# Ternary weight parts with a ScalarE sign, and other places for GpSimd's list and for low parts

### What is the reference?

```python
def ternarize_weights(w):
    gamma = jnp.mean(jnp.abs(w))
    return jnp.sign(jnp.round(w / (gamma + EPS))) * gamma

def bitlinear(x, w):                    # in the forward pass the straight-through terms cancel
    x_hat = absmax_quant(layer_norm(x)) # the clip touches only the largest entry of a row, by EPS
    return jnp.einsum('bsd,od->bso', x_hat, ternarize_weights(w))

def ffn(x):
    h = jax.nn.gelu(bitlinear(x, w_fc), approximate=False)
    return bitlinear(h, w_proj)

def attn(x):
    q, k, v = jnp.split(x @ W + b, 3, axis=-1)
    qn = q / jnp.linalg.norm(q, axis=1, keepdims=True)   # norms over the 2048 tokens
    kn = k / jnp.linalg.norm(k, axis=1, keepdims=True)
    return qn * jnp.sum(kn * v, axis=1, keepdims=True)

x = x + 0.5 * ffn(_layernorm(x))
x = x + attn(_layernorm(x))
x = x + 0.5 * ffn(_layernorm(x))
```

### What was edited?

It does four things. GpSimd's list gets another order: the two first chains of row statistics come before the wait for the second ternary part of `wp`, and in each tile the loads of x (and in tile 1 of W) come behind the first two chains; in tiles 6 and 10 the loads of W rows for the quadratic stage stand around the first chain. The low parts of `GH` move from steps 0 to 3 of the quadratic stage to steps 2 and 3. The statistics of tile 0's next rows are taken at steps 2 and 4, where they were taken at 4 and 10. And in three of the eight ternary parts (the last of `wf`, the last two of `wp`) ScalarE makes sign(w + threshold) as f16, at steps 6, 8 and 10 of tile 0, and one VectorE instruction takes the minimum of it and (above the upper threshold); the VectorE mask of those three parts is gone.

```diff
--- before.py
+++ after.py
@@ -146,6 +146,7 @@
         xT0 = qT
 
         q_tmp = muT[:].rearrange("p (r d) -> p r d", r=2)
+        sign16 = muT[:].bitcast(F16).rearrange("p (s d) -> p s d", d=D)
         GH = [region(a, 2048, F16).rearrange("p (h c d) -> p h c d", h=2, c=DC) for a in (4104, 2048)]
         q_rows = qT[:].rearrange("p k t -> p (k t)")[:, 0:2048].bitcast(F32)
         QW = [[q_rows[:, 0:D], q_rows[:, D:2 * D]], [Gacc[:, 0, :], Gacc[:, 1, :]]]
@@ -222,7 +223,7 @@
         total_ready = sem("total_ready")
         scal = sem("scalars_chain")
         thr_f = sem("thr_f")
-        low_ready = sem("mask_ready")
+        low_ready, sign_ready = sem("mask_ready"), sem("sign_ready")
         tern_f, tern_p = sem("tern_f"), sem("tern_p")
         tsum_ready, tsum_saved = sem("tsum_ready"), sem("tsum_saved")
 
@@ -482,24 +483,25 @@
 
             def tile(n, gram, nxt):
                 o, r = quad_of(n, 0)
+                if r == STEPS:
+                    load_row(o, 0, DC + 3, 8)
+                    load_row(o, 1, 2 * DC + 3, 9)
+                if n == 1:
+                    post(0)
+                elif gram:
+                    rows_A(n - 1, 0, 2)
+                if r == STEPS:
+                    load_row(o, 0, 0, 10)
+                    load_row(o, 1, 1, 12)
+                post(2 * n - 1)
+                if n == 1:
+                    for c in range(4):
+                        load_WT(c)
                 if n < NT - 2:
                     if n == NT - 4:
                         pool.wait_ge(u_lo, 8)
                     load_x(2 * (n + 2))
                     load_x(2 * (n + 2) + 1)
-                if n == 1:
-                    for c in range(4):
-                        load_WT(c)
-                if n == 1:
-                    post(0)
-                elif gram:
-                    rows_A(n - 1, 0, 2)
-                if r == STEPS:
-                    load_row(o, 0, DC + 3, 8)
-                    load_row(o, 1, 2 * DC + 3, 9)
-                    load_row(o, 0, 0, 10)
-                    load_row(o, 1, 1, 12)
-                post(2 * n - 1)
                 if r == 0:
                     pool.wait_ge(g_lo, DC * (o + 1))
                     load_row(o, 0, DC, 0)
@@ -537,11 +539,11 @@
             pool.wait_ge(s_wp[3], 16)
             load_x(2)
             load_x(3)
+            rows_F(1)
+            rows_F(2)
             pool.wait_ge(tern_p, 2)
             load_x(4)
             load_x(5)
-            rows_F(1)
-            rows_F(2)
             pool.wait_ge(tern_p, 4)
             nc.gpsimd.memset(hlA[:, 0, :, D:D + 2], 1.0).then_inc(one_set, 1)
             nc.gpsimd.memset(hlA[:, 1, :, D:D + 2], 0.0).then_inc(one_set, 1)
@@ -877,10 +879,10 @@
 
             def quad(o, r):
 
-                if 0 <= r < DC:
-                    if r == 0:
-                        act.wait_ge(gram_saved, DC * TPB * (o + 1))
-                    nc.scalar.activation(GH[o][:, 0, r, r * P:D], Gacc[:, r, r * P:D], ACT.Copy).then_inc(g_hi, 1)
+                if r == 0:
+                    act.wait_ge(gram_saved, DC * TPB * (o + 1))
+                for c in {0: (0,), 1: (1, 2), 2: (3,)}.get(r, ()):
+                    nc.scalar.activation(GH[o][:, 0, c, c * P:D], Gacc[:, c, c * P:D], ACT.Copy).then_inc(g_hi, 1)
                 if r == 5:
                     act.wait_ge(gt_ready, 2 * o + 1)
                     k = 0
@@ -945,6 +947,19 @@
                 wait(act, abs_act, sums_done[0])
                 nc.scalar.activation(view, src, ACT.Abs, accum_out=dst).then_inc(abs_act, 1)
                 sums_done[0] += 1
+
+            def sign(k):
+
+                if k > 0:
+                    act.wait_ge((tern_f, tern_p)[k - 1], (DC + 3, 3)[k - 1])
+                else:
+                    act.wait_ge(thr_p, 3)
+                j = min(k, 1)
+                view, src = sign16, wp_st[1][:, 4 * (k - 1):4 * k, :]
+                if k == 0:
+                    view = sign16.rearrange("p (h c) d -> p h c d", h=2)
+                    src = wf_st[:, :, 3 * D:4 * D].rearrange("p (h c) d -> p h c d", h=2)
+                nc.scalar.activation(view, src, ACT.Sign, bias=theta[:, j, 0:1]).then_inc(sign_ready, 1)
 
             def abs_sum_p(c):
                 act.wait_ge(s_wp[c], 16)
@@ -970,6 +985,8 @@
             def first(b):
                 if b == 0:
                     abs_sum_p(2)
+                if b in (6, 8, 10):
+                    sign((6, 8, 10).index(b))
 
 
             def scaled(b):
@@ -1161,9 +1178,9 @@
 
             def quad(o, r):
 
-                if 0 <= r < DC:
-                    dve.wait_ge(g_hi, DC * o + r + 1)
-                    V.tensor_tensor(GH[o][:, 1, r, r * P:D], Gacc[:, r, r * P:D], GH[o][:, 0, r, r * P:D],
+                for c in {2: (0,), 3: (1, 2, 3)}.get(r, ()):
+                    dve.wait_ge(g_hi, DC * o + c + 1)
+                    V.tensor_tensor(GH[o][:, 1, c, c * P:D], Gacc[:, c, c * P:D], GH[o][:, 0, c, c * P:D],
                                     ALU.subtract).then_inc(g_lo, 1)
                 if r == 0:
                     dve.wait_ge(mu_saved, DC * TPB * (o + 1))
@@ -1173,6 +1190,7 @@
                     V.scalar_tensor_tensor(mu16[:, :, 1], mu[:], 1.0 / MU, mu16[:, :, 0], ALU.mult, ALU.subtract
                                            ).then_inc(mu_split, 1)
                 if r == DC:
+                    dve.wait_ge(g_lo, DC * (o + 1))
                     for c in range(DC):
                         last = V.tensor_scalar(diag[o][0][:, c, :], id32[:], mu[:, c:c + 1], None, ALU.mult)
                     last.then_inc(mu_diag, 1)
@@ -1291,7 +1309,7 @@
             def next_rows(n, s, with_q):
 
                 K = 2 * n
-                if s == (4 if with_q or n == 0 else 2):
+                if s == (4 if with_q else 2):
                     stats_F(n, 0, with_q)
                 if s == 8:
                     row_F(K)
@@ -1299,7 +1317,7 @@
                     sum_rows(K)
                 if s in (10, 11, 12):
                     low_F(K, s - 10)
-                if s == (12 if with_q else 10):
+                if s == (12 if with_q else 4 if n == 0 else 10):
                     stats_F(n, 1, with_q)
 
             def make_blocks(q, part):
@@ -1400,13 +1418,21 @@
 
                 if pieces:
                     dve.wait_ge(*pieces[-1])
+                masks[0] += 1
                 V.tensor_scalar(low, src, theta[:, j, 1:2], None, ALU.is_lt).then_inc(low_ready, 1)
-                dve.wait_ge(low_ready, len(pieces) + 1)
+                dve.wait_ge(low_ready, masks[0])
                 V.scalar_tensor_tensor(dst, src, theta[:, j, 0:1], low, ALU.is_gt, ALU.subtract, saturate=False
                                        ).then_inc(done, 1)
                 pieces.append((done, sum(d is done for d, _ in pieces) + 1))
 
-            pieces = []
+            pieces, masks = [], [0]
+
+            def ternary_signed(k, src, dst, signs, done):
+
+                dve.wait_ge(sign_ready, k + 1)
+                V.scalar_tensor_tensor(dst, src, theta[:, min(k, 1), 0:1], signs, ALU.is_gt, ALU.min, saturate=False
+                                       ).then_inc(done, 1)
+                pieces.append((done, sum(d is done for d, _ in pieces) + 1))
 
             def ternary_f(a, w):
                 ternary(0, wf_st[:, :, a:a + w].rearrange("p (h c) d -> p h c d", h=2), wf_quarter(a // D),
@@ -1461,8 +1487,11 @@
 
                 if b == 0:
                     abs_sum_p(3)
-                if b in (3, 7):
-                    ternary_f((2 if b == 3 else 3) * D, D)
+                if b == 3:
+                    ternary_f(2 * D, D)
+                if b == 7:
+                    ternary_signed(0, wf_st[:, :, 3 * D:4 * D].rearrange("p (h c) d -> p h c d", h=2), wf_quarter(3),
+                                   sign16.rearrange("p (h c) d -> p h c d", h=2), tern_f)
                 if b == 1:
                     dve.wait_ge(total_ready, 2)
                     V.tensor_reduce(gam[:, 1:2], A[0][:, 0:4], AX.X, ALU.add).then_inc(scal, 1)
@@ -1473,8 +1502,11 @@
                                     ).then_inc(thr_p, 1)
                     V.scalar_tensor_tensor(cs[:], gam[:, 1:2], MEAN, cs[:], ALU.mult, ALU.mult).then_inc(thr_p, 1)
                     dve.wait_ge(thr_p, 3)
-                if b in (1, 5, 9, 11):
-                    ternary_p((1, 5, 9, 11).index(b))
+                if b in (1, 5):
+                    ternary_p((1, 5).index(b))
+                if b in (9, 11):
+                    i = (9, 11).index(b)
+                    ternary_signed(i + 1, wp_st[1][:, 4 * i:4 * i + 4, :], wp[:, 4 * (i + 2):4 * (i + 2) + 4, :], sign16, tern_p)
                 if b == 15:
                     dve.wait_ge(tsum_ready, 1)
                     V.tensor_copy(Tsum[:], HG[:]).then_inc(tsum_saved, 1)
```

### Where does the old version spend its time?

How to read it: one execution, slowest core, us unless ns; L and a number is a source line. 1 busy time by engine, 2 the same in 40 slices (tenths; PEclk the granted TensorE clock), 3 DMA queues, 4 the chain that set the end, 5 groups by cost and what they waited for, 6 DMA issues and landing times.

```text
span 1066.5 us, 16810 instructions
## 1 busy us (share of the span) xinstructions
PE 1029.5 (97%) x5204; PEld 485.7 (46%) x5204; DVE 777.8 (73%) x1362; ACT 742.9 (70%) x1634; POOL 434.4 (41%) x1124
## 2 busy tenths in 40 slices
PE   3998999999998999999999999999999999999997
PEld 1433454545454554454544545454444444444443
DVE  7988878787857666878778586668776767766644
ACT  6855868696868645778587585566777868766874
POOL 0258636363646437415354143434332334333311
PEclk9999999999999999999999999999999999999999
DMA  9569666569665547566647485765676777766754
GB/s 351 129 122 203 119 128 114 124 129 188 120 138 115 113 77 146 105 95 115 119 78 126 85 171 103 167 140 99 125 141 131 137 136 131 135 111 114 138 120 108
DMA packets 437001, 139.80 MB, mean 131 GB/s; under 512 B 425904, under 2 KB 425904, under 8 KB 436400
## 3 DMA queue, kind: packets, MB, share of 16 engines
q1 hardware_dynamic: 430848, 123.00, 61.0%
q0 software_dynamic: 4512, 15.73, 5.1%
q10 hardware_dynamic: 1552, 0.01, 0.1%
HBM read 25.17 MB, written 8.39 MB: 31 GB/s over the span
## 4 chain that ended last, share of the span: by engine, by line
PE 81%; DVE 6%; POOL 3%; issue 3%; ACT 3%; DMA 3%; SPq 0%; ACTq 0%; POOLq 0%; DVEq 0%
PE A L621 34%; PE H L570 17%; PE HY L570 9%; PE S L657 8%; PE HG L570 4%; PE S L638 3%; PE SQ L732 2%; PE SQ L638 1%; DMA scratch<-scratch 1%; DVE scratch L1099 1%; DVE SB L1403 1%; PE H L562 1%; PE SQ L744 1%; DVE wp L1405 1%; ACT scratch L875 1%
## 5 line engine op out<-in xcount | busy, mean ns | idle before, releaser
L621 PE MATMUL A<-wp,scratch 128*128 128x512 fp8e4 x1984 | 468.1, 379 | 0.1
L621 PEld LDWEIGHTS A<-wp,scratch 128*128 128x128 f16 x1984 | 193.9, 98 | 234.7 <-DMA scratch<-scratch 0.8
L1099 DVE SCALAR_TENSOR_TENSOR scratch<-scratch,kap 128x512 f16<-128x512 f32 x256 | 190.8, 746 | 107.1 <-ACT scratch L868 105.9
L570 PE MATMUL H<-wf,xT 128*128 128x512 fp8e4 x960 | 227.1, 379 | 4.0 <-DVE HG L1087 3.3
L868 ACT ACTIVATE scratch<-scratch,kap 128x512 f16<-128x512 f32 x256 | 184.7, 722 | 8.5 <-DMA scratch<-scratch 0.3
L875 ACT ACTIVATE scratch<-scratch 128x512 fp8e4<-128x512 f32 x256 | 157.4, 615 | 0.0
L570 PEld LDWEIGHTS H<-wf,xT 128*128 128x128 f16 x960 | 92.6, 98 | 114.2 <-DVE HG L1087 6.1
L461 POOL TENSOR_TENSOR g_half<-g_tot 128x8 f32<-128x8 f32 x32 | 8.4, 262 | 299.3 <-ACT scratch L875 299.2
L570 PE MATMUL HY<-wf,xT 128*128 128x512 fp8e4 x480 | 123.2, 379 | 0.0
L860 ACT ACTIVATE scratch<-scratch,hscale 128x512 f32<-128x512 f32 x60 | 43.3, 721 | 107.3 <-DVE scratch L1093 107.2
L860 ACT ACTIVATE scratch<-HY,hscale 128x512 f32<-128x512 f32 x60 | 41.0, 684 | 81.1 <-PE HY L570 81.1
(11 more groups left out here) (248 smaller groups left out, 1475.6 us busy)
## 6 DMA issues: line engine op xcount, KB each, us to landing
out<-X SPq DMA_DIRECT2D x32, 256.0 KB, 2.5
X<-x POOLq DMA_DIRECT2D x14, 512.0 KB, 5.2
X<-wfT SPq DMA_DIRECT2D x4, 1024.0 KB, 9.9
scratch<-scratch SPq DMA_TRANSPOSE x256, 3.2
qT<-WT POOLq DMA_DIRECT2D x12, 256.0 KB, 3.0
Gacc<-WT POOLq DMA_DIRECT2D x12, 256.0 KB, 3.7
X<-wpT SPq DMA_DIRECT2D x2, 1024.0 KB, 16.0
scratch<-wpT SPq DMA_DIRECT2D x2, 1024.0 KB, 16.5
```

Of the source, the lines that this page charges most:

```text
L570: last = nc.tensor.matmul(dst[:], xT_block(G // 2, rows, h, c), wf[:, G % 2, block, c, :], start=start and c == 0 and h == 0, stop=False, ...
L621: last = nc.tensor.matmul(A_of(u)[:], GT[:, Q % T_RING, 4 * h + f, :], wp[:, 4 * j + f, :], start=(first and f == 0 and h == 0), stop=(las ...
L1099: V.scalar_tensor_tensor(g[:, D:2 * D], gf[:, Q % G_RING, :], kap[:, 0:1], g[:, 0:D], ALU.mult, ALU.subtract).then_inc(lo_done, 1)
```

### How fast was the old version?

| | before |
|---|---|
| median of 3 runs | 1070.48 us (1069.92 to 1070.48) |
| profiled execution | 1068.32 us, span 1066.5 us |
| mean granted TensorE clock | 0.997 |
| busy: TensorE matmul | 1029.5 us (97%) |
| busy: VectorE | 777.8 us (73%) |
| busy: ScalarE | 742.9 us (70%) |
| busy: GpSimd | 434.4 us (41%) |
| TensorE idle before its first transposes | 15.0 us |

### What did the forecast say?

TensorE was taken to set the time, busy 1029.5 of 1066.5 us, with some 20 us of waits to win. Gains of 3.4 + 0.8 + 2.0 + 2.3 + 1.5 = 10.0 us gave 1060.5 us, between 1055.0 and 1066.0.

### Did it help?

The edit hardly moved the run time (-0.37%).

The changed kernel takes 1066.05 us (median of 5 runs, 1065.44 to 1067.96) against 1070.48 us before. The ratio is 0.9963, with a 95% interval of 0.9948 to 0.9978: faster by 4.4 us, less than half of the 10.0 us forecast, and 0.05 us above the upper end of the range. The profiled executions took 1065.69 us (span 1063.9) and 1068.32 us (span 1066.5), so the two traces differ by 2.6 us in span.

What follows compares the result with a forecast made beforehand.

Steps and rivals of the forecast that it cites:

- the term for the loads of W: Turn to tile 1: W loads issued later, behind two chains, save 2 of TensorE's 3.2 us transposing-DMA wait.
- the strongest way to end slower: Tile 1: later 3 MB of loads and ScalarE's signs hold up transposes and gelus, 1074 us; slower 0.03.
- The row statistics ahead of the load's wait: Tile 0: GpSimd's statistics put ahead of the wait for a ternary part save 2.0 + 1.4 = 3.4 us.
- the three signs: Tile 0: three masks given to ScalarE take 3.8 us from VectorE; 0.8 us of TensorE waits at tile 1 counted.
- The quadratic stage: Quadratic stage: moved low parts save 2.3 us for HG's late seed, earlier W row fetch 1.5 us at the reduction.
- VectorE's late seed of HG: Quadratic stage: TensorE loses 2.8 us to it; low parts at steps 2 and 3 save 2.3 us.
- the reduction that waits for a W row: Reduction at L1216: 2.6 us wait follows a late W row; fetching ahead of the first chain saves 1.5 us.

### Why was the prediction wrong?

**The main cause.** The change puts GpSimd's loads of W and x behind two of its chains of small operations, and there they collide with transposing DMAs that TensorE needs a few microseconds later. With the same loads cut to a quarter of their bytes and nothing moved, the changed kernel took 1055.5 us instead of 1066.05. That is 10.6 us, more than twice the 4.4 us that the change gained. In the trace of the changed kernel the waits for these transposes are 5.1 us in tile 1 with some 2.3 us of lower clock behind it, 2.2 us in tile 3 and 1.3 us in tile 5, 10.9 us together; 0.9 us of them, in tile 3, is still there with the short loads.

**The step that failed** is the term for the loads of W. The prediction took the 3.16 us wait for a transposing DMA, at 99.67 us in the kernel before, as something that the later place of the loads would mostly remove, and counted 2 us of gain, with the remark that the same bytes may hold up later transposes. The old wait did go, in full, but the bytes held up later transposes by 10.9 us in the trace, so the term was a loss where a gain was counted. The mechanism was seen: the prediction named it as the strongest way to end slower, at 1074 us. It stood beside the sum and not in it. A hint of its size was in the trace of before, in the queue of the transposes:

```profile
89.33 6.57 SPq L322 DMA_TRANSPOSE xT<-scratch  x1
```

This transpose was issued 2.7 us after the last of 3 MB of loads and held its queue for 6.57 us, where the next two for `xT`, at 99.12 and 102.73 us, held it for 1.30 and 1.51 us. The new place could be estimated from the same trace: two chains of 6.9 and 5.8 us, begun at 82.2 us where the loads stood, end at about 95 us, less the 3.4 us of lead that was forecast, and so among just these transposes (it was 91.7 us). The gap was in not asking which transfer stands next at the new place and who waits for it.

**The loads cannot simply be put back.** With them at the front of each tile the kernel took 1066.6 us, since GpSimd, now free at 67 us, issued them ahead of other transposes and TensorE waited 6.9 us. With them some 27 us later it took 1060.1 us at the median, from 1055.1 to 1068.0 us, and in the trace of the slowest of these runs TensorE waited 5.3 us for a transpose of hidden activations that took 15.8 us to land.

**The row statistics ahead of the load's wait** were forecast at 3.4 us (2.0 us of waiting and 1.4 us of lower clock), and the three signs at 0.8 us, 4.2 us together. TensorE reached its first product of tile 1 3.40 us earlier (76.72 against 80.12 us). Without the signs it was 2.60 us earlier (77.52 us), so the statistics gave 2.6 us of their 3.4: the lower clock went, but of the wait for ScalarE 1.1 us were left in that kernel and 1.2 us in the changed one. The mechanism was right and the size somewhat too large.

**The three signs** were read as 3.8 us less for VectorE, of which 0.8 us reach TensorE, and so they did. But without them the kernel took 1065.95 us, the same time: the lead was lost in the next wait for `xT`. VectorE's relief was in part returned by waiting for ScalarE (2.9 us). The term had the right size in the trace and none in the time.

**The quadratic stage** was forecast at 3.8 us (2.3 for VectorE's late seed of HG, the sum that it writes there before TensorE adds to it, and 1.5 for the reduction that waits for a W row) and was worth more. With its edits undone the kernel took 1074.7 us, 8.6 us more. In the traces 6.0 us of that are the old waits (2.8 us for the seed, 2.5 for the reduction, 0.7 for ScalarE), about 2 us a lower granted clock between 360 and 460 us, and 0.8 us a longer wait for `xT` in tile 3. The two waits named were the right ones, and both went in full. What was missed was the third wait of 0.7 us and the clock, which was lower behind the wait for the reduction in that kernel (0.51) but not in the kernel before (1.00). Without this part the change would have made the kernel slower (ratio 1.0041 to the kernel before, 1.0019 to 1.0063).

**That waits on two engines stand behind each other** was missed as well. With a quarter of the loads' bytes in the kernel before, the 3.2 us wait went and the time stayed at 1070.9 us; in its trace VectorE's seed of HG was then waited for instead (3.3 us), with a lower clock behind it. With short loads the change takes the time from 1070.9 to 1055.5 us, 15.4 us. So the order of work gained more than the forecast 10.0 us, and the collision took 10.6 us of it.

The Trainium skill, page "DMA: Bandwidth & Descriptors", section "Issuing engines are not separate DMA queues", says that transfers started by different engines run on the same 16 DMA engines and interleave. The traces agree: GpSimd's loads and SyncE's transposes are issued by different engines, and the transpose that lands in 5.8 us beside 0.75 MB takes 12.2 us beside 3 MB.

### What carries over to other kernels?

Moving a bulk load moves a burst. Before moving it, find in the trace the transfers that will be in flight at the new time, and the engine that waits for each, and give that a price as well as the wait that goes. A load whose bytes are not needed for some 50 us (W, issued from 91.7 us and first read at 146.1 us) can still stop the limiting engine at once, through a small transfer behind it.

To test such a cause, keep every instruction and its place and shrink only the bytes. Moving the load again mixes in the collision at the next place. And where the limiting engine waits at several places close together, the first wait can be worth nothing alone and all of its length together with the others.

### What did the runs show of the hardware?

The granted clock fell after some of TensorE's waits and not after others. It was at its lower level after waits of 5.06 us (0.51 from 104 to 110 us, changed kernel) and 6.90 us (0.52 from 84 to 90 us, loads at the front of each tile). It also fell after one of 1.98 us (0.56 from 60 to 63 us, kernel before), but not after the one of 3.16 us, at 99.67 us in the same trace:

```profile
60.00:63.00 3.00, 2.95 (x8) 1.09 (x9) 2.96 (x2) 1.34 (x3) 0.00 (x0) 0.56 0.46 87
...
99.60:104.00 4.40, 4.33 (x21) 2.00 (x22) 4.40 (x7) 1.51 (x4) 3.73 (x9) 1.00 1.35 183
```

Even the same wait can end either way. TensorE's wait for the reduction in the quadratic stage was 2.57 us in the kernel before, with a granted clock of 1.00 behind it (407 to 410 us), and 2.48 us with the edits of that stage undone, with 0.51 (411.8 to 415 us). The wait of 1.95 us for the seed of HG in tile 5 left eight matmuls at 1.90 us in the kernel before and at 2.43 us in the same kernel with short loads.

The length of a wait alone doesn't tell whether the clock falls behind it. So the cost of a wait of a few microseconds is read with the durations of the matmuls after it.
